# Factor half 1 summed in one VectorE pass, its bias on GpSimd, and shorter steps from the context maximum to the first product

**Profiler page.** One profiled execution on the slowest core, in us unless ns is written; L12 is line 12 of the kernel. 1 busy time (PEld: TensorE's weight loads), 2 busy tenths in 40 slices (PEclk: granted clock), 3 DMA queues, 4 the chain that ended last, 5 costly groups with the idle time before them and its releaser, 6 DMA issues.

```text
span 222.5 us, 2204 instructions; the slowest of 8 cores (218.3 to 222.5 us)
## 1 busy us (share of the span) xinstructions
PE 121.2 (54%) x714; PEld 86.9 (39%) x714; DVE 174.9 (79%) x225; ACT 155.2 (70%) x231; POOL 83.5 (38%) x49
## 2 busy tenths in 40 slices
PE   5000033364330000000196999998859999999994
PEld 2000022252220000000073666544433888888883
DVE  0249599979999698986879999999998999981111
ACT  2399899899999961998049999899765747530000
POOL 1000069977900000799910004899798000000000
PEclk9999999999999999999997999999976999999999
DMA  4999999999999999999999766999700010112111
GB/s 141 250 312 311 364 345 345 333 355 334 351 342 346 355 345 346 349 283 323 339 345 333 231 233 197 340 286 323 306 0 0 15 37 24 50 52 70 47 47 50
DMA packets 9231, 52.58 MB, mean 236 GB/s; under 512 B 1026, under 2 KB 3074, under 8 KB 3076
## 3 DMA queue, kind: packets, MB, share of 16 engines
q1 hardware_dynamic: 9220, 52.44, 70.5%
HBM read 50.34 MB, written 2.10 MB: 236 GB/s over the span
## 4 chain that ended last, share of the span: by engine, by line
DVE 40%; DMA 29%; PE 18%; issue 6%; SPq 3%; ACT 3%; DVEq 0%; ACTq 0%
DMA stage<-x_rest 15%; PE ps_f L822 10%; DVE cmx L528 7%; DMA wq<-c_rest 7%; DMA stage<-c_rest 7%; DVE xo L632 5%; DVE sqm L533 4%; DVE xnT L649 4%; PE ps_att L743 4%; PE ps_f L753 3%; DVE f_lo L657 3%; DVE f_lo L689 2%; DVE xnT L552 2%; DVE xo L696 1%; DVE xnT L564 1%
## 5 line engine op out<-in xcount | busy, mean ns | idle before, releaser
L716 PE MATMUL ps_t<-ident,nbuf 128*128 128x128 f32 x128 | 24.9, 359 | 44.9 <-POOL nbuf L368 25.1
L822 PE MATMUL ps_f<-f_hi,xnT 128*128 128x256 f16 x256 | 42.9, 273 | 0.2 <-DVE f_lo L689 0.2
L716 PEld LDWEIGHTS ps_t<-ident,nbuf 128*128 128x128 f32 x128 | 20.3, 187 | 51.1 <-POOL nbuf L368 28.9
L822 PE MATMUL ps_f<-f_lo,xnT 128*128 128x256 f16 x128 | 34.9, 273 | 0.0
L533 DVE TENSOR_REDUCE sqm<-ps_att 128x1 f32<-128x1024 f32 x22 | 26.3, 1218 | 10.8 <-ACT ps_att L425 10.8
L743 PE MATMUL ps_att<-wq,xqT 128*128 128x512 bf16 x112 | 28.4, 402 | 2.2 <-DVE wq L569 2.2
L735 PE MATMUL ps_t<-ident,sc 128*128 128x128 f32 x4 | 1.5, 385 | 48.2 <-DVE sc L619 25.6
L822 PEld LDWEIGHTS ps_f<-f_hi,xnT 128*128 128x128 f16 x256 | 25.0, 98 | 3.4 <-issue 0.4
L703 DVE SCALAR_TENSOR_TENSOR xo<-ps_f,sc,xo 128x256 f32<-128x256 f32 x16 | 7.7, 480 | 16.9 <-PE ps_f L822 16.9
L735 PEld LDWEIGHTS ps_t<-ident,sc 128*128 128x128 f32 x4 | 0.6, 157 | 49.6 <-DVE sc L619 25.9
L417 ACT ACTIVATE f_hi<-stage 128x1024 f32<-128x1024 f32 x18 | 18.8, 1046 | 1.3 <-DMA stage<-x_rest 1.1
(11 more groups left out here) (125 smaller groups left out, 328.2 us busy)
## 6 DMA issues: line engine op xcount, KB each, us to landing
stage<-x_rest SPq DMA_DIRECT2D x9, 1024.0 KB, 21.1
stage<-fac SPq DMA_DIRECT2D x8, 1024.0 KB, 18.5
stage<-c_rest SPq DMA_DIRECT2D x7, 1024.0 KB, 14.7
ctxo<-fac SPq DMA_DIRECT2D x6, 1024.0 KB, 6.8
wq<-c_rest SPq DMA_DIRECT2D x5, 1024.0 KB, 14.6
xo<-x_own SPq DMA_DIRECT2D x4, 1024.0 KB, 11.5
ctxo<-c_own SPq DMA_DIRECT2D x4, 1024.0 KB, 27.4
wq<-x_rest SPq DMA_DIRECT2D x3, 1024.0 KB, 34.2
```

What stands on the lines that cost most here:

```text
L716: last = pe.transpose(dst[:, k * P:(k + 1) * P], src[:, k * P:(k + 1) * P], ident[:, :])
L822: last = pe.matmul(dst, nT[:, t, s, k * P:(k + 1) * P], ff[:, cb, k, :], start=(k == 0 and i == 0), stop=(k == KT - 1 and i == len(parts) ...
```

**Timings so far.**

- time, median of 3 runs: 224.53 us (223.44 to 225.2)
- the profiled execution's own time: 224.3 us
- its span, slowest core (core 4): 222.5 us
- spans of the 8 cores: 218.3 to 222.5 us
- busy: TensorE, VectorE, ScalarE, GpSimd: 121.2, 174.9, 155.2, 83.5 us
- chain that ended last, by engine: VectorE 40%, DMA 29%, TensorE 18%, issue 6%, ScalarE 3%
- HBM read: 50.34 MB, 236 GB/s over the span
- GpSimd add or subtract, 128x1024 f32: 2.36 us each
- VectorE sum of 8 ranks, 128x256 from 128x2048 (line 657): 2.28 us
- VectorE split of summed factors from SBUF, 128x1024 (line 689), with GpSimd idle and with GpSimd busy: 1.28 and 2.55 us
- ScalarE scaling of ctx tile 0 (line 443), then its offset (line 451): 1.15 and 1.06 us

**Computes.**

```python
def fp8_quant_dequant(v):                 # one maximum over the whole tensor, all four batches
    scale = 448.0 / max(amax(abs(v)), 1e-12)
    return float8_e4m3fn(clip(v * scale, -448, 448)) / scale

x = x + einsum('bmk,bkn->bmn', fp8_quant_dequant(layernorm(x)), fp8_quant_dequant(ctx)) + mask
h = layernorm(x)
x = x + einsum('btd,rde->bte', h, factors) / sqrt(8) + bias
```

**Patch.** The last ctx unit is loaded in two halves under two semaphores, and its maximum is taken in two passes. The fp8 preparation of x tile 4 moves from after the ctx maximum to between the last ctx units. The first ctx tile is scaled on VectorE while ScalarE makes its offset from the unscaled tile with a combined scale; before, both were ScalarE steps, one after the other. For factor half 1, the host lays the ranks out in two groups of four, four adjacent for each column; GpSimd adds the groups as before, and one VectorE reduction over four adjacent values writes the sum into the two PSUM tiles of the first product, which therefore waits for the last two `add` steps; before, two VectorE adds in SBUF did it. The bias is spread over the partitions at the start, kept in SBUF and added by GpSimd; before, VectorE added it from PSUM. The mask and bias loads move to ScalarE's queue. The orders of all engines are new. Not shown below are declarations and semaphore names.

```diff
-QSEQ = [('x', t) for t in range(Q_EARLY)] + [('c', k) for k in range(KT)] + [('x', t) for t in range(Q_EARLY, TB)]
+QSEQ = [('x', t) for t in (0, 1, 4, 2, 3)] + [('c', k) for k in range(KT)] + [('x', t) for t in range(Q_EARLY, TB)]
...
-PIECES = [[(0, 4), (4, 4)], [(0, 2), (2, 4), (6, 2)]]
+SCALED_ACT = [q for q in QSEQ if q != ('c', 0)]
+
+
+PIECES = [[(0, 4), (4, 4)], [(0, 4), (4, 2), (6, 2)]]
...
 SCALAR_EARLY = """
-    scale.x0 offset.x0 scale.x1 offset.x1 above.x1 scale.x2 floor.x1 offset.x2 above.x2 scale.x3 floor.x2
-    offset.x3 above.x3 scale.x4 floor.x3 offset.x4
+    scale.x0 offset.x0 scale.x1 offset.x1 above.x1 scale.x4 floor.x1 offset.x4 scale.x2 offset.x2
+    above.x2 scale.x3 floor.x2 offset.x3 above.x3 floor.x3
 """
 SCALAR_ORDER = """
-    scale.c0 offset.c0 scale.c1 offset.c1 scale.c2 offset.c2 scale.c3 offset.c3 scale.c4 offset.c4
-    scale.c5 offset.c5 scale.c6 scale.c7 offset.c6 scale.x5 offset.c7 offset.x5 scale.x6 above.x5
-    offset.x6 floor.x5 above.x6 scale.x7 square.0 floor.x6 offset.x7 norm.0 square.1 high.0 square.2
-    norm.1 bound.00 above.x7 high.1 bound.01 norm.2 square.3 floor.x7 high.2 square.4 norm.3 fhigh.00
-    high.3 fhigh.01 norm.4 square.5 square.6 high.4 bound.10 norm.5 high.5 norm.6 high.6 square.7 norm.7
-    bound.11 high.7 bound.12 fhigh.10 fhigh.11 fhigh.12
+    offset.c0 scale.c1 offset.c1 scale.c2 offset.c2 scale.c3 offset.c3 scale.c4 offset.c4 scale.c5
+    offset.c5 scale.c6 offset.c6 scale.c7 offset.c7 scale.x5 offset.x5 scale.x6 above.x5 offset.x6
+    floor.x5 above.x6 scale.x7 square.0 floor.x6 offset.x7 norm.0 square.1 above.x7 high.0 norm.1
+    bound.00 square.2 high.1 bound.01 floor.x7 square.3 norm.2 fhigh.00 fhigh.01 high.2 square.4 norm.3
+    high.3 square.5 norm.4 norm.5 high.4 square.6 bound.10 high.5 norm.6 square.7 high.6 norm.7 bound.11
+    high.7 bound.12 fhigh.10 fhigh.11 fhigh.12
 """
 VECTOR_ORDER = """
-    round.c0 less.c0 round.c1 less.c1 round.c2 less.c2 round.c3 less.c3 round.c4 less.c4 round.c5
-    less.c5 round.c6 less.c6 round.c7 less.c7 ranks.4 add.0 ranks.5 add.1 inverse.0 add.2 ranks.6
-    inverse.1 add.3 low.0 ranks.7 inverse.2 add.4 low.1 add.5 twos.8 inverse.3 ftop.0 low.2 inverse.4
-    fscale.0 add.6 flow.00 bias.0 low.3 bias.1 flow.01 twos.9 bias.2 add.7 inverse.5 result.00 low.4
-    inverse.6 bias.3 result.01 twos.10 low.5 bias.4 twos.11 result.02 twos.12 low.6 inverse.7 twos.13
-    result.03 twos.14 result.04 twos.15 low.7 ftop.1 bias.5 fscale.1 bias.6 result.05 flow.10 result.06
-    flow.11 flow.12 bias.7 result.07 result.10 result.11 result.12 result.13 result.14 result.15
-    result.16 result.17
+    round.c0 less.c0 round.c1 less.c1 round.c2 less.c2 round.c3 less.c3 round.c4 round.c5 less.c4
+    round.c6 less.c5 round.c7 less.c6 less.c7 ranks.4 add.0 ranks.5 add.1 inverse.0 add.2 ranks.6
+    inverse.1 add.3 low.0 ranks.7 add.4 low.1 ftop.0 inverse.2 fscale.0 add.5 inverse.3 flow.00 add.6
+    low.2 flow.01 twos.8 inverse.4 twos.9 low.3 inverse.5 twos.10 result.00 add.7 twos.11 low.4
+    result.01 inverse.6 twos.12 low.5 result.02 twos.13 inverse.7 low.6 result.03 twos.14 twos.15 low.7
+    ftop.1 result.04 fscale.1 result.05 flow.10 flow.11 result.06 flow.12 result.07 result.10 result.11
+    result.12 result.13 result.14 result.15 result.16 result.17
 """
 POOL_ORDER = """
-    fours.8 round.x5 round.x6 less.x5 fours.9 fours.10 fours.11 less.x6 round.x7 less.x7 fours.12
-    fours.13 fours.14 fours.15
+    round.x5 less.x5 fours.8 fours.9 bias.0 round.x6 less.x6 bias.1 round.x7 less.x7 bias.2 bias.3
+    fours.10 fours.11 bias.4 fours.12 fours.13 fours.14 fours.15 bias.5 bias.6 bias.7
 """
 TENSOR_ORDER = """
-    ranks.0 chunk.0 ranks.1 chunk.1 third.0 chunk.2 third.1 chunk.3 chunk.4 ranks.2 chunk.5 third.2
-    chunk.6 third.3 third.4 chunk.7 ranks.3 third.5 third.6 third.7 product.3 turn.0 product.4 turn.1
-    product.5 turn.2 product.6 fmax.0 turn.3 bspread.0 product.7 turn.4 second.00 second.01 turn.5
-    second.02 turn.6 second.03 second.04 turn.7 second.05 fmax.1 second.06 second.07 second.10 second.11
-    second.12 second.13 second.14 second.15 second.16 second.17
+    ranks.0 chunk.0 chunk.1 third.0 ranks.1 chunk.2 ranks.2 chunk.3 third.1 chunk.4 chunk.5 third.2
+    third.3 chunk.6 chunk.7 third.4 third.5 third.6 third.7 ranks.3 product.3 turn.0 product.4 turn.1
+    product.5 fmax.0 product.6 turn.2 product.7 turn.3 second.00 second.01 turn.4 second.02 turn.5
+    second.03 turn.6 second.04 turn.7 second.05 fmax.1 second.06 second.07 second.10 second.11 second.12
...
-            f = cb * KT + k
-            buf, first = (stage, 2) if f_slot(f)[0].tensor is stage[:, 0, :].tensor else (ctxo, 2 + ST)
-            i = (f if f < len(f_slots) else f - F_AGAIN) - first
-            return buf[:, i:i + n, 0:BW]
+            return ps_att[1 - k // 4][:, k % 4 * BW:(k % 4 + n) * BW].rearrange("p (k n) -> p k n", k=n)
...
+            if QSEQ[m] == ('c', 0):
+
+                y = nbuf[:, 0, :]
+            d = ps_att[1][:, :] if QSEQ[m] == ('x', 4) else dscr[:, m % ND, :]
+            return y, d, q
...
-
-            sp.dma_start(rows[:, 0:D], mask).then_inc(mask_in, 16)
-            sp.dma_start(biasr[:, :], bias).then_inc(bias_in, 16)
+                    sp.wait_ge(cabs_done, u + 1 if u < C_UNITS - 1 else C_UNITS + 1)
...
+                        sp.dma_start(ring_slot(i)[:, 0:D], src[:, 0:D]).then_inc(half_in, 16)
+                        sp.dma_start(ring_slot(i)[:, D:2 * D], src[:, D:2 * D]).then_inc(st_in[ring_of(i)], 16)
+                    else:
+                        sp.dma_start(ring_slot(i), src).then_inc(st_in[ring_of(i)], 16)
 
...
+                    po.wait_ge(f_pooled, f - KT)
                 s = f_slot(f)[0]
                 po.tensor_tensor(s[:, 0:D], s[:, 0:D], s[:, D:2 * D], ALU.add).then_inc(f_pooled, 1)
...
 
-            run_order(POOL_ORDER, {'round': round_y, 'less': subtract, 'fours': add_ranks})
+            def add_bias(t):
+
+                po.wait_ge(n_done, t + 1)
+                po.tensor_tensor(xo[:, t, 0:OWN], xo[:, t, 0:OWN], biasb[:, :], ALU.add).then_inc(biased, 1)
+
+            run_order(POOL_ORDER, {'round': round_y, 'less': subtract, 'fours': add_ranks, 'bias': add_bias})
...
+            act.dma_start(rows[:, D:D + OWN], bias).then_inc(bias_in, 16)
             act.wait_ge(const_ready, 1)
...
+                    act.wait_ge(sw_ready, 2)
                 act.activation(y, y, ACT.Copy, scale=col(SX if QSEQ[m][0] == 'x' else SW)).then_inc(y_scaled, 1)
...
-                act.wait_ge(y_scaled, m + 1)
-                act.activation(d, y, ACT.Abs, scale=ULP_AT).then_inc(d_done, 1)
+                if QSEQ[m] == ('c', 0):
+
+                    act.activation(d, c_tile(0)[0], ACT.Abs, scale=col(SWD)).then_inc(d_done, 1)
+                else:
+                    act.wait_ge(y_scaled, SCALED_ACT.index(QSEQ[m]) + 1)
+                    act.activation(d, y, ACT.Abs, scale=ULP_AT).then_inc(d_done, 1)
...
+            def ctx_max_last():
+
+                src, arrival = c_unit(C_UNITS - 1)
+                for j, landed in enumerate(((half_in, 16), arrival)):
+                    dve.wait_ge(*landed)
+                    dve.tensor_reduce(cmx[:, C_UNITS - 1 + j:C_UNITS + j], src[:, j * D:(j + 1) * D], AX_X, ALU.max,
+                                      apply_absolute_value=True).then_inc(cabs_done, 1)
...
+                dve.tensor_scalar(col(SWD), col(TMP2), FP8_MAX, ULP_AT, ALU.mult, ALU.mult).then_inc(sw_ready, 1)
                 dve.tensor_scalar(col(SW), col(TMP2), FP8_MAX, None, ALU.mult).then_inc(sw_ready, 1)
...
                 y, d, _ = quantised(m)
+                if QSEQ[m] == ('c', 0):
+                    dve.wait_ge(lifted, 1)
                 dve.wait_ge(d_done, m + 1)
...
+            spread_row(bias_spread, biasb[:, :], ps_f[:, 0:OWN], bias_kept)
...
             x_max()
             x_scale()
-            ctx_until(C_UNITS)
-            dve.wait_ge(cabs_done, C_UNITS)
+            ctx_until(C_UNITS - 3)
+            round_y(QSEQ.index(('x', 4)))
+            ctx_until(C_UNITS - 2)
+            subtract(QSEQ.index(('x', 4)))
+            ctx_until(C_UNITS - 1)
+            ctx_max_last()
+            dve.wait_ge(cabs_done, C_UNITS + 1)
             dve.tensor_reduce(col(CTOP), cmx[:, :], AX_X, ALU.max).then_inc(ctop_ready, 1)
-            round_y(Q_EARLY - 1)
             ctx_scale()
-            subtract(Q_EARLY - 1)
-            dve.wait_ge(sw_ready, 1)
+            dve.wait_ge(sw_ready, 2)
+
+            dve.tensor_scalar(nbuf[:, 0, :], c_tile(0)[0], col(SW), None, ALU.mult).then_inc(lifted, 1)
             step(dve.tensor_scalar(col(ACD), col(AC), 1.0 / FP8_MAX, None, ALU.mult))
             step(dve.scalar_tensor_tensor(col(ALPHA), col(W), 0.5 / FP8_MAX, col(ACD), ALU.mult, ALU.mult))
...
+            def col_sum(f):
+                k = f - KT
+                return ps_att[1 - k // 4][:, k % 4 * BW:(k % 4 + 1) * BW]
+
```

(83 more changed lines are left out.)

**Outcome.** Run time went down by 5.9%.

The kernel after takes 211.21 us (median of 4 runs, 210.88 to 211.35) against 224.62 us for the kernel before in the same comparison: a ratio of 0.9412, 95% interval 0.9371 to 0.9453, or 13.4 us less. The profiled execution took 211.19 us, with a span of 209.4 us on its slowest core, again core 4. Executions in a slower state are left out of the medians from here on: three of the thirteen of the kernel before beside the last two experiments, and one of the four with the bias adds on VectorE, whose profile is therefore read on a core that was not slowed, core 4.

The account below looks back on a forecast made before the run. VectorE was taken to bound the kernel from the last ctx load to the second product, TensorE from there. 224.5 less 5.0 (head) and 5.5 (middle), tail unchanged, gave 214.0 us, range 210.5 to 218.5.

Parts of the forecast that it names:

- the head: Last ctx load to first rounding of ctx: 4.5 us saved, plus about 0.5 from moving two small loads off sync.
- the middle: Ahead of the second product: VectorE work falls some 8 us; with ScalarE and TensorE close behind, 5.5 us counted.
- the tail: Second product to the end: sixteen tiles at 2.64 us and four transposes, as before; half 1's reductions fit beside them.
- the SBUF-only add of 2.58 us: Ahead of the second product: one of the pair of half 1 adds that VectorE loses.
- an extra step or a hold by GpSimd in the head: Between last ctx load and first rounding of ctx: 0.4 us deducted from the savings.
- Its parts, 1.1, 2.8 and 1.1 less 0.4: Before the first rounding of ctx: halved maximum 1.1, moved x tile 4 2.8, parallel scaling 1.1, less 0.4 us.
- an earlier start of the head moves the end by as much: VectorE sets the pace from last ctx load to second product, whose earlier start moves the end; no separate size.
- halving the maximum: After the last ctx load: halving the 2.29 us maximum gives 1.1 us.
- GpSimd's earlier x tile 7: Ahead of the second product: GpSimd prepares x tile 7 earlier; no size given.
- four transposes: From the second product on: TensorE runs them beside sixteen tiles at 2.64 us, as before.
- slack: Once the second product starts, TensorE sets the pace, so VectorE time saved later does not move the end.
- The way to a slower time: GpSimd's bias adds, 9.4 us in all, delay half 1 and the middle gives nothing: near 229 us; slower 0.03.

Follow-up runs that it names:

- the last two experiments: Kernel after with half 1's reduction writing to SBUF instead of PSUM, 211.07 us; kernel before with only the two half 1 adds made one reduction, 222.11 us.

**Why the prediction was right in its direction and range, and where it was off.**

The forecast was 214.0 us, 210.5 to 218.5; the kernel takes 211.21, near the lower end. Its sum was 5.0 us from the head, 5.5 from the middle and nothing from the tail. Measured on core 4 it is 5.4, 8.9 and minus 1.5, and 0.3 at the end. That the time fell within the range is in part luck: the middle gave 3.4 us more than forecast and the tail took back 1.5, and without the second miss the kernel would have ended at some 209.7 us, below the range.

**The main cause.** VectorE's stretch from the first factor sum to the split of half 0 fell from 36.9 to 28.0 us, and with it fell TensorE's path to the second product, which hung on VectorE's adds before. The change takes away both VectorE's work and its stalls beside GpSimd, and reorders GpSimd and TensorE so that nothing else holds it there. That the second product waits for this stretch shows where VectorE was loaded again: with the bias adds back on VectorE the stretch took 33.3 us, the second product followed the split within 0.15 us, and the kernel took 220.28 us. A VectorE instruction with two inputs in SBUF stands until GpSimd's current one ends: a 256-wide add of 0.42 us took 2.58 us before. The Trainium skill, "SBUF — State Buffer", section "Who interferes with whom", says that a VectorE instruction with two SBUF inputs contends with a GpSimd instruction that reads SBUF, and that a reduction never does on this chip. The traces agree: with the reduction of half 1 put back as two SBUF adds the kernel took 223.44 us, with stalls of 11.7 us in the tail, and with the reduction writing to SBUF instead of PSUM it took 211.07 us and its reductions 1.21 us each.

**Only a smaller part was seen ahead.** The forecast took the SBUF-only add of 2.58 us as work to be removed, allowed 0.4 us for an extra step or a hold by GpSimd in the head, and had the split that took 2.55 instead of 1.28 us beside a busy GpSimd only as a number in a table. It did not see that the stall decides what each part of the change is worth. The parts do not add up. Undone one at a time from the kernel after, the one-pass sum costs 12.2 us, the bias on GpSimd 9.1 and the new orders 8.6, together more than twice the 13.4 us. Alone in the kernel before, the one-pass sum gives 2.0 us and the head 1.5.

**The head, forecast at 5.0 us, measured 5.4** at the start of the factor sums on core 4, and 4.4 on average over the cores. (Its parts, 1.1, 2.8 and 1.1 less 0.4, add up to 4.6, not to the 4.5 that was carried on.) Of the 5.4 us, 4.9 lie ahead of the first rounding of ctx and 0.5 behind it. Right in size, but not in what carries it: alone in the kernel before, the head gave 1.5 us in time. GpSimd then still waited for factor 8 until 133.8 to 135.8 us, and VectorE, 2.6 us earlier on average, stood longer beside it: the first pair of half 1's SBUF adds took 4.9 us on average instead of 3.3. The step "an earlier start of the head moves the end by as much" holds only with the new order, in which GpSimd begins with x tile 5 at 133.1 us. In the parts, halving the maximum was put at 1.1 us. With the head alone the last maximum ended no earlier than before on average over the cores (108.5 against 108.3 us), and in the kernel after it ended 1.1 us earlier (107.1). In the profiles of the other four kernels with the whole head it ended at 107.4 to 107.9 us, so part of the 1.1 us is scatter; the moved mask and bias loads, which these have and the head alone has not, were not tried by themselves.

**The middle, forecast at 5.5 us, measured 8.9: the term that was mis-sized.** The forecast counted about 8 us of VectorE's work and then cut them, because ScalarE and TensorE were nearly as busy. They were busy, but mostly in waiting order behind VectorE and GpSimd. With all operations of the change and the old orders the middle was 34.8 us and the kernel 219.77 us; so the orders give 6.8 of the 8.9 us there. The forecast named GpSimd's earlier x tile 7 and gave it no number. GpSimd's place was a large part: with the old orders TensorE waited 1.83 us for x tile 6, and VectorE 1.44 us behind that.

**TensorE's clock was left out.** Before, TensorE was busy 2.42 of 4 us around 160 us, and the granted clock fell to 0.50, 1.2 GHz, for 166 to 170 us; the last product of the first stage took 4.96 us. After, it was busy for 4.00 of 4 us there and stayed at 1.00, and that product took 3.63. The Trainium skill, "TensorE: Matmul & The Clock Gate", section "What's actually happening", tells of a gate that halves the clock according to how busy the array has been. The traces agree with that in core 4's rows, before and after. What the half clock costs can be read where only some cores had it, in the kernel before with the one-pass sum alone: that product took 3.63 us on a core at 1.00 and 6.58 on one at 0.50, and the way from the first factor sum to the split of half 1 took 60.5 and 61.6 us. So a clock at half for the whole of that product cost 1.1 us there. On two cores where it was low for a part of it (5.2 and 5.3 us) it cost nothing, and in the change as a whole its share was not isolated.

**The tail, forecast as unchanged, gave back 1.5 us.** The forecast counted four transposes there "as before", but one of the four stood ahead of the second product before. It is about 1.0 us of TensorE. TensorE's idle time in the tail grew by 0.4 us, from 0.4 to 0.8. The forecast also held VectorE's time behind the start of the second product to be slack. It was not: before, TensorE waited 0.17 us for the split of half 1, after, 0.1 us, and with the bias adds back on VectorE the tail grew by 3.0 us, with the two SBUF adds by 12.0.

**The way to a slower time** was that GpSimd's bias adds would wait for late tiles and delay half 1. They cost 1.28 us each, near the 1.2 forecast; only one waited, 1.89 us, and half 1's split came at 185.4 us, just as TensorE needed it.

**What to carry to other kernels.**

Before pricing VectorE work, look at where its instructions have two SBUF inputs while GpSimd runs: here such instructions stood for up to 2.2 us, nearly a whole GpSimd instruction of 2.36, and once for 4.2. A reduction over adjacent values did not stand (1.21 us beside a busy GpSimd), nor did an instruction with one of its two inputs in PSUM (1.21 us, as without GpSimd). Where two engines are coupled in this way, the price of a part depends on what the other engine does at that time, so a part tried alone (2.0 us here) says little of its worth within the whole (12.2 us). An order that starts an engine on data that has landed, rather than on a load in flight, is needed before an earlier upstream step can pay.

**What the runs showed of the hardware that was not expected.**

- Two short dependent SBUF adds cost two stalls, not one. In the kernel with the two adds the first took 1.77 us and the second 2.46, for 0.68 and 0.42 of work: GpSimd's next instruction had begun between them.
- A waiting VectorE instruction can be passed over. In the kernel before with the head of the change alone, on core 3, a 512-wide add of 0.69 us of work took 4.90 us: it stood through the end of one GpSimd instruction and the whole of the next. VectorE, then GpSimd:

```profile
150.43 4.90 DVE L695 TENSOR_TENSOR ctxo<-ctxo 128x512 f32<-128x512 f32 x1
```

```profile
150.10 2.36 POOL L403 TENSOR_TENSOR xqT<-dscr,xnT 128x1024 bf16<-128x1024 f32 x1
152.41 2.37 POOL L398 TENSOR_TENSOR xnT<-xnT,dscr 128x1024 f32<-128x1024 f32 x1
```

- GpSimd pays as well. Two of its sums took 5.28 us beside those adds and 4.87 us in the kernel after; a bias add that met VectorE's split took 1.67 instead of 1.28 us.
- The first sixteen matmuls of factor 0 took 6.50 us in the kernel after, and those of factor 1 3.45, both at a granted clock of 1.00 in the rows. TensorE had idled 24 us and run one small transpose ahead of the first. The first sixteen took about twice as long as the second; why the rows show full clock for them stays open.
